# A small vision layer: attention product made transposed, and one product that gives both the token rows and the router logits

**Profile.** One profiled execution on the slowest core, in us unless ns is written; L12 is line 12 of the kernel. 1 busy time (PEld: TensorE's weight loads), 2 busy tenths in 40 slices (PEclk: granted clock), 3 DMA queues, 4 the chain that ended last, 5 costly groups with the idle time before them and its releaser, 6 DMA issues.

```text
span 184.0 us, 3008 instructions
## 1 busy us (share of the span) xinstructions
PE 171.9 (93%) x1093; PEld 154.9 (84%) x1093; DVE 74.1 (40%) x282; ACT 49.2 (27%) x141; POOL 38.7 (21%) x57
## 2 busy tenths in 40 slices
PE   7799999999999997899999999999999999999850
PEld 3477788857769996799999999999999999999720
DVE  0041784589781340223212412502402312347793
ACT  3000003958202211132032123113113123133273
POOL 6000373015057740040004004004004004012010
PEclk9999999999999999999999999999999999999997
DMA  6999999991018964990992496297298397452304
GB/s 128 337 413 338 407 382 372 380 368 47 0 31 248 418 265 121 377 347 19 345 353 75 139 388 236 61 418 265 72 409 280 81 417 260 130 147 64 110 17 115
DMA packets 14354, 43.16 MB, mean 235 GB/s; under 512 B 1967, under 2 KB 6386, under 8 KB 11138
## 3 DMA queue, kind: packets, MB, share of 16 engines
q1 hardware_dynamic: 13022, 40.40, 62.1%
q0 software_dynamic: 1216, 2.51, 4.2%
q10 hardware_dynamic: 100, 0.05, 0.1%
HBM read 32.59 MB, written 10.36 MB: 233 GB/s over the span
## 4 chain that ended last, share of the span: by engine, by line
PE 77%; DMA 6%; POOL 6%; DVE 4%; issue 3%; SPq 1%; ACT 1%; POOLq 0%; ACTq 0%; DVEq 0%
PE bank L782 34%; PE bank L871 15%; POOL x_rows L551 6%; PE bank L613 5%; PE bank L624 4%; PE bank L644 3%; DMA patch_sb<-patches 2%; DMA x_rows<-patch_sb,row_idx 2%; PE bank L889 2%; DMA xg<-x_rows 2%; PE bank L702 2%; PE bank L773 2%; PE bank L922 1%; PE bank L765 1%; PE bank L654 1%
## 5 line engine op out<-in xcount | busy, mean ns | idle before, releaser
L782 PE MATMUL bank<-xT,w_sb 128*128 128x208 f32 (+6 forms) x512 | 76.0, 307 | 0.9 <-DVE xT L1284 0.7
L782 PEld LDWEIGHTS bank<-xT,w_sb 128*128 128x128 f32 x512 | 73.8, 190 | 1.4 <-DVE xT L1284 0.9
L1393 DVE TENSOR_TENSOR hid<-gated,bank 128x208 f32<-128x208 f32 (+6 forms) x64 | 21.1, 330 | 73.3 <-ACT gated L1026 73.3
L871 PE MATMUL bank<-hid,w_sb 128*128 128x208 f32 (+5 forms) x224 | 34.6, 312 | 0.0
L1026 ACT ACTIVATE gated<-bank 128x208 f32<-128x208 f32 (+6 forms) x64 | 19.9, 311 | 53.8 <-PE bank L782 53.8
L871 PEld LDWEIGHTS bank<-hid,w_sb 128*128 128x128 f32 x224 | 33.2, 190 | 0.1
L563 POOL DMA_INDIRECT home_rows<-y_sb,home_idx x12 | 11.6, 966 | 76.8 <-ACT y_sb L1017 74.9
L613 PE MATMUL bank<-patch_sb,tok_w_sb 128*128 128x288 f32 x48 | 12.8, 420 | 1.1 <-DMA patch_sb<-patches 0.9
L613 PEld LDWEIGHTS bank<-patch_sb,tok_w_sb 128*128 128x128 f32 x48 | 9.2, 198 | 4.9 <-DMA patch_sb<-patches 2.6
L1007 ACT ACTIVATE yT<-bank 128x416 f32<-128x416 f32 (+5 forms) x7 | 3.2, 461 | 33.1 <-PE bank L871 33.1
L599 PE MATMUL bank<-warm_b 128*128 128x512 bf16 x23 | 8.1, 445 | 1.2 <-DVE warm_b L1080 1.2
(11 more groups left out here) (142 smaller groups left out, 162.6 us busy)
## 6 DMA issues: line engine op xcount, KB each, us to landing
w_sb<-w SPq DMA_DIRECT2D x24, 1024.0 KB, 7.2
x_rows<-blank SPq DMA_DIRECT2D x1, 5160.0 KB, 25.8
patch_sb<-patches SPq DMA_DIRECT2D x5, 288.0 KB, 5.2
home_rows<-y_sb SPq DMA_DIRECT2D x4, 320.0 KB, 9.8
patch_sb<-home_rows SPq DMA_DIRECT2D x5, 224.0 KB, 4.7
attn_w_sb<-attn_w SPq DMA_DIRECT2D x1, 1024.0 KB, 8.1
late_rows<-y_sb SPq DMA_DIRECT2D x2, 320.0 KB, 11.5
late_tok<-late_rows SPq DMA_DIRECT2D x5, 112.0 KB, 2.2
```

The costliest lines, as they stand in the source:

```text
L782: last = pe.matmul(bank[:, m % 4, which * SLOTS:which * SLOTS + width], w13_sb[:, par, which, c0:c0 + 128], x[:, k, 0:width], start=(k == ...
L871: last = pe.matmul(bank[:, 4, m * w:(m + 1) * w], w2_sb[:, par, t, m * 128:(m + 1) * 128], hid[:, t, 0:w], start=(t == 0), stop=(t == MT - 1))
L1393: dve.tensor_tensor(hid[:, m, 0:w], gated[:, m % 2, 0:w], bank[:, m % 4, SLOTS:SLOTS + w], ALU.mult).then_inc(s_hid, 1)
```

**Timings so far.**

- median of 3 runs: 186.39 us
- profiled execution, its own time: 185.92 us
- profiled execution, span: 184.0 us
- mean granted TensorE clock: 0.995
- TensorE matmul busy (PE): 171.9 us, 93%
- VectorE busy (DVE): 74.1 us, 40%
- ScalarE busy (ACT): 49.2 us, 27%
- GpSimd busy (POOL): 38.7 us, 21%
- gate and up products of the experts (L782): 76.0 us, 512 matmuls
- down products of experts 0 to 6 (L871): 34.6 us, 224 matmuls
- chain that ended last, by engine: PE 77%, DMA 6%, POOL 6%, DVE 4%, issue 3%

**Computes.**

```python
h = tok(x)                                            # patches @ W + b, class token, positions
h = _layernorm(h + softmax(causal(rope(h Wq + bq) rope(h Wk + bk)^T / 16)) (h Wv + bv) Wf^T + bf)
logits = h @ gate                                     # 256 x 8
w, selected = top_k(logits, 2); w = softmax(w)
out = sum over the two selected e of w_e * (silu(h W1_e) * (h W3_e)) W2_e    # 256 -> 1024 -> 256
h = _layernorm(h + out)
```

**Patch.** The probabilities are divided by their sums before they are transposed (VectorE for groups 0 and 1, GpSimd for the rest), and the attention product is made with d on the partitions. VectorE adds `hb`, which ScalarE makes once from `hT` and a bias column. A product with `[identity | router weights less their mean over d]` turns this sum into rows and gives logits that lack only the factor 1/std, which is put on the gap of the two chosen logits later. ScalarE normalises all six groups from PSUM. The transposes of `hT` and of the normalised rows, their copies and twelve of 23 warming matmuls go, and the orders of the engines are rearranged. The score is made with its sign turned, so that its minimum is the bias of the exponential.

```diff
-GROUP_WARM, ROUTE_WARM, SELECT_WARM = 1, 4, 3
+SELECT_WARM = 3
+GAP = 128
+BLOCK = GAP + 2 * E
+SCALED_BY_VECTOR = 2
...
+            sp.dma_start(gate_sb[:], gate).then_inc(s_gate, 16)
+            with nc.allow_non_contiguous_dma(reason="256 numbers, laid out one per partition"):
+                sp.dma_start(bf_col[:], bf.rearrange("(m p) -> p m", p=128)).then_inc(s_gate, 16)
             sp.dma_start(attn_w_sb[:], attn_w).then_inc(s_attn_w, 16)
-            sp.dma_start(gate_sb[:], gate).then_inc(s_bias, 16)
-            sp.dma_start(bf_rows[:], bf.partition_broadcast(GT)).then_inc(s_bias, 16)
...
         @block.gpsimd
...
-            for g in range(NG):
-                again(g)
+            for g in range(SCALED_BY_VECTOR, NG):
+                n = GROUP[g]
+                pool.wait_ge(s_prob_inv, g + 1)
+                pool.tensor_scalar(prob[0:n, g, 0:n], prob[0:n, g, 0:n], prob_inv[0:n, g:g + 1], None, ALU.mult).then_inc(s_share, 1)
+            for g in range(NG + 1):
+                if g < NG:
+                    shifts((g,), s_rstd, s_shift)
+                if g >= 1:
+                    again(g - 1)
...
         @block.tensor
...
+            def front_sums():
+
+                pe.wait_ge(s_gate, 32)
+                pe.wait_ge(s_unit, 1)
+                for k in range(DT):
+                    pe.matmul(bank[:, FRONT_BANK, 0:E], ones_f[:], gate_sb[:, k, :], start=(k == 0), stop=(k == DT - 1))
+                for m in range(DT):
+                    for k in range(DT):
+                        last = pe.matmul(bank[:, FRONT_BANK, E + m:E + m + 1], attn_w_sb[:, 3, k, m * 128:(m + 1) * 128],
+                                         vec[:, V_BV + k:V_BV + k + 1], start=(k == 0), stop=(k == DT - 1))
+                last.then_inc(s_gate_mm, 1)
...
+            def attention(g):
+
+                n = GROUP[g]
+                pe.wait_ge(s_probT, g + 1)
+                pe.wait_ge(s_v, g + 1 if g < 4 else NG)
+                if g in SCORE_BANK[1:]:
+                    pe.wait_ge(s_score, 2 * SCORE_BANK.index(g) + 2)
+                for m in range(DT):
+                    last = pe.matmul(turned(g)[:, m, :], v_sb[0:n, g, m * 128:(m + 1) * 128], probT[0:n, g % 2, 0:n], start=True, stop=True)
+                last.then_inc(s_attn_mm, 1)
+
+            def pre(g):
+
+                n = GROUP[g]
+                pe.wait_ge(s_preT, g + 1)
+                for k in range(DT):
+                    last = pe.matmul(bank[0:n, PRE_BANK[g], k * (GAP + E):(k + 1) * (GAP + E)], preT[:, g % 2, k, 0:n], unit[:, k, :],
+                                     start=True, stop=True)
+                last.then_inc(s_pre_mm, 1)
+
+            pe.wait_ge(s_attn_w, 16)
+            pe.wait_ge(s_hT, 1 + DT)
+            queries_keys(0, 0)
+            queries_keys(0, 1)
+            pe.wait_ge(s_hT, 1 + 2 * DT)
+            front_sums()
+            queries_keys(1, 0)
             pe.wait_ge(s_rope, 2)
             scores(0)
+            pe.wait_ge(s_bias_col, 1)
+            queries_keys(1, 1)
+            value_projection()
+            pe.wait_ge(s_cst, 16)
+            probs_transposed(0)
+            probs_transposed(1)
             pe.wait_ge(s_vf_w, 1)
             values(0)
             values(1)
-            pe.wait_ge(s_rope_mul, 4)
-            token_rows(0)
             pe.wait_ge(s_rope, 4)
             scores(1)
+            attention(0)
             scores(2)
-
-            def probs_transposed(g):
-                n = GROUP[g]
-                pe.wait_ge(s_prob, g + 1)
-                if g < 2:
-                    pe.wait_ge(s_score, 4 + 2 * g)
-                else:
-                    pe.wait_ge(s_probT, g - 1)
-                pe.transpose(bank[0:n, PROB_BANK[g % 2], 0:n], prob[0:n, g, 0:n], cst[0:n, C_ID:C_ID + n]).then_inc(s_probT_mm, 1)
-
-            def attention(g):
-
-                n = GROUP[g]
-                pe.wait_ge(s_probT, g + 1)
-                pe.wait_ge(s_v, g // 2 + 1)
-
-                if g >= 2:
-                    pe.wait_ge(s_pre, g - 1)
-                pe.matmul(bank[0:n, ATTN_BANK[g % 2], 0:D], probT[0:n, g % 2, 0:n], v_sb[0:n, g, :],
-                          start=True, stop=True).then_inc(s_attn_mm, 1)
-
-            def h1_transposed(g):
-                n = GROUP[g]
-                finished(pe, g, s_h1, s_h1_late)
-                if g < 2:
-                    pe.wait_ge(s_resid, 4 - 2 * g)
-                else:
-                    pe.wait_ge(s_h1T, g - 1)
-                for k in range(DT):
-                    last = pe.transpose(bank[:, H1T_BANK[g % 2], k * 128:k * 128 + n], h1[0:n, g, k * 128:(k + 1) * 128],
-                                        cst[0:n, C_ID:C_ID + n])
-                last.then_inc(s_h1T_mm, 1)
-
-            def logits(g):
-
-                b = 0 if g < BATCHES[1][0] else 1
-                n, c = GROUP[g], g - BATCHES[b][0]
-                pe.wait_ge(s_h1T, g + 1)
-                for k in range(DT):
-                    last = pe.matmul(bank[0:n, LOGIT_BANK[b], c * E:(c + 1) * E], h1T[:, g, k, 0:n], gate_sb[:, k, :],
-                                     start=(k == 0), stop=(k == DT - 1))
-                if g + 1 == BATCHES[b][1]:
-                    last.then_inc(s_logit_mm, 1)
+            attention(1)
+            values(2)
+            pe.wait_ge(s_unit, 2)
+            pre(0)
+            probs_transposed(2)
+            pre(1)
+            values(3)
+            attention(2)
+            probs_transposed(3)
+            values(4)
+            pre(2)
+            attention(3)
+            probs_transposed(4)
+            values(5)
+            pre(3)
+            probs_transposed(5)
+            attention(4)
+            attention(5)
...
-            for g in range(NG + 3):
-                if g + 2 < NG:
-                    probs_transposed(g + 2)
-                if g + 1 < NG:
-                    attention(g + 1)
-                if 2 <= g < 4:
-                    pe.wait_ge(s_resid, 6)
-                    keep_warm(GROUP_WARM, (7,))
...
-                if 3 <= g:
-                    h1_transposed(g - 3)
-                if 4 <= g:
...
-                    logits(g - 4)
-                    if g < SPLIT + 4:
-                        keep_warm(GROUP_WARM, (7,))
-            logits(NG - 1)
-            pe.wait_ge(s_pre, NG)
-
-            keep_warm(ROUTE_WARM, (2, 3, 4))
             ahead(0)
-            keep_warm(SELECT_WARM, (2, 3, 4))
-
+            pre(4)
+            pre(5)
             first_rows(range(SPLIT))
             pe.wait_ge(s_place, 1)
-            keep_warm(1, (1,))
+            keep_warm(1, (7,))
             ahead(1)
-            keep_warm(SELECT_WARM, (2, 3, 4))
+            keep_warm(SELECT_WARM, (7,))
...
         @block.scalar
...
+            def normalise_pre(g):
+
+                n = GROUP[g]
+                act.wait_ge(s_shift, g + 1)
+                act.wait_ge(s_logit, g + 1)
+                act.activation(in_two(h1[0:n, g, :]), pre_rows(g), ACT.Identity, scale=rstd[0:n, g:g + 1],
+                               bias=shift[0:n, g:g + 1]).then_inc(s_h1, 1)
+
+            for g in range(NG):
             for g in range(NG):
...
+                normalise_pre(g)
                 if g + 2 < NG:
+                    root(g + 2, s_mv, s_std)
...
         @block.vector
...
+            def front_in():
+
+                dve.wait_ge(s_gate_mm, 1)
+                dve.wait_ge(s_gate, 32)
+                dve.tensor_tensor(bias_col[:], bank[:, FRONT_BANK, E:E + DT], bf_col[:], ALU.add)
+                for k in range(DT):
+                    last = dve.scalar_tensor_tensor(out=centred[k], in0=bank[:, FRONT_BANK, 0:E], scalar=-1.0 / D, in1=gate_sb[:, k, :],
+                                                    op0=ALU.mult, op1=ALU.add)
+                last.then_inc(s_centred, 1)
+                dve.wait_ge(s_centred, 1)
+                dve.sem_inc(s_bias_col, 1)
+                dve.sem_inc(s_unit, 1)
...
+            def one_over_sum_scaled(g):
+                n = GROUP[g]
+                one_over_sum(g)
+                dve.wait_ge(s_prob_inv, g + 1)
+                dve.tensor_scalar(prob[0:n, g, 0:n], prob[0:n, g, 0:n], prob_inv[0:n, g:g + 1], None, ALU.mult).then_inc(s_scaled, 1)
+
+            rope(0, 0)
+            rope(0, 1)
+            front_in()
+            rope(1, 0)
+            masked(0)
+            masked(1)
+            rope(1, 1, lambda: one_over_sum_scaled(0))
+            one_over_sum_scaled(1)
+            dve.tensor_copy(h1_x2[:, :, HOME_COL:XW], tags[:, 1]).then_inc(s_tags, 1)
+            masked(2)
+            masked(3)
 
...
+            def turned_in(g):
 
                 n = GROUP[g]
                 dve.wait_ge(s_attn_mm, g + 1)
-                dve.wait_ge(s_prob_inv, g + 1)
-                dve.wait_ge(s_resid, g + 1)
-                dve.scalar_tensor_tensor(out=pre[0:n, g, :], in0=bank[0:n, ATTN_BANK[g % 2], 0:D], scalar=prob_inv[0:n, g:g + 1],
```

(182 more changed lines are left out.)

158 lines of the change are left out of this document (43 added, 115 removed).

**Forecast.** VectorE, feeding both paths, was taken as the bound: 3.0 us less work and 1.5 us fewer waits start the dispatch 4.5 us earlier, some 4.2 us reaching the end; 182.2 us predicted, range 179.6 to 185.2.

**Effect.** Run time went up by 3.0%.

The changed kernel is slower. Its median is 191.79 us over four executions (190.91 to 194.14), that of the kernel before 186.18 us; the ratio is 1.0303, with a 95% interval of 1.0246 to 1.036. The profiled execution of the changed kernel took 191.00 us, with a span of 189.2 us; before it was 185.92 and 184.0 us.

The account below looks back on a forecast made before the run.

Parts of the forecast that it names:

- The work taken from VectorE, 3.0 us: VectorE before the dispatch: cheaper additions and reductions, normalisations moved, bias row and negations gone, less added centring and scaling; 3.0 us less.
- the two divisions and the centring, put at 1.1 us: Work added to VectorE before the dispatch: centring and the scaling of two probability tiles, estimated at 1.1 us.
- I expect about 1.5 us of waits to vanish: VectorE before the dispatch: waits such as the 0.60 us before the places go, about 1.5 us in all.
- VectorE works nearly without a break from about 28 us on: Claim that VectorE, feeding both expert 0 and the dispatch, is almost always busy from about 28 us.
- The two routings run while the statistics are still made: Logits no longer wait for layer norm, transposes and copies, so routing overlaps the statistics; tied to about 1.5 us of waits vanishing.
- The dispatch was forecast at 47.7 us: GpSimd's twelve indirect DMAs were to start near 47.7 us instead of 52.17, 4.5 us earlier.
- The two paths: Expert 0's matmuls, and the dispatch feeding expert 1, which ends last by about 1.2 us; about equal after the change.
- The rival in which TensorE idles before the first selected rows and its clock falls: Expert 0 slower at first, plus later attention weights and longer GpSimd queue: 187.5 us; slower by over 1% had chance 0.06.
- The later landing of the attention weights: Part of the 187.5 us rival: attention weights land later behind the 256 scattered bias numbers; no separate size given.

**Why the prediction was wrong.**

The prediction was a gain of about 4 us, to 182.2 us; the kernel lost 5.6 us (191.79 against 186.18 us, ratio 1.0303). **The main cause of the loss is the order of VectorE's queue, made costlier by TensorE's clock; the gain never came, because the work saved on VectorE turned into waits.**

The loss first. The changed kernel routes the second batch of tokens first and makes the layer-norm statistics of groups 3 to 5 after it, all ahead of the first selection. That holds back both paths to the experts: the selection begins at 51.98 us instead of 47.76, and the dispatch, which needs the last normalised rows, at 54.55 instead of 52.17. TensorE is idle for 6.18 us in front of the selection, falls to 0.50 of its clock, and does the next twelve products in 4.53 us instead of 2.38. With selection and statistics put back ahead of the second routing, the dispatch was back at 52.52 us and the ratio fell to 1.0157; with 24 warming matmuls in the idle stretch and the order left, to 1.0198; with the order put back and eight warming matmuls, to 1.0033 (0.9987 to 1.0079). So the order is worth about 1.5%, the warming 1.1 to 1.2%, and both together the 2.7% that was to be explained. The intervals of the single repairs are about 1% wide to each side, so which of the two is larger isn't settled; that both together remove the loss is. The order stands first because it also opens the idle stretch in which the clock falls: put back, that stretch shrinks from 6.18 to 1.84 us. The twelve warming matmuls left out of the kernel before, with nothing else changed, cost 0.5% (1.0046, 1.0003 to 1.0089).

The gain: with both repairs and all of the changed arithmetic the kernel took 186.58 us beside 185.73 us, and not some 4 us less. Up to the end of the routings, statistics, first row index and first selection VectorE was then busy 22.98 us instead of 25.25 and idle 12.12 us instead of 8.95.

Point by point:

- **The work taken from VectorE, 3.0 us: right in kind, a third too large.** For the same work, from the first rotation to the first selection, it is busy 23.24 us instead of 25.25, 2.0 us less. The prices of the additions and the logit reductions (0.39 and 0.17 us) were right; the two divisions and the centring, put at 1.1 us, took 2.1.
- **"I expect about 1.5 us of waits to vanish": wrong, and the first step that failed.** VectorE's idle time over this work grew from 8.95 to 12.81 us. Old waits of 4.9 us did vanish, but new ones of 8.8 us came. The forecast held that VectorE works nearly without a break from about 28 us on, and so treated it as the bound; in the kernel before it was idle for 6.2 of the 23.2 us from 28.0 to 51.2. In the changed kernel it waited 4.1 us for square roots, instead of 1.0, which ScalarE has queued behind copies of values and probabilities (and behind a table load of 1.28 us, at 37.42 instead of 34.31), and 2.9 us at once for the second scores. Of these, only the part in front of the second scores was tried: with the two divisions on ScalarE it became 1.2 us shorter, and the ratio 1.0232. Which of the other waits would have to go for a gain is open.
- **"The two routings run while the statistics are still made": true in the source, and harmful. This is the step that turned no gain into a loss.** VectorE takes in the logits of the last group at 46.19 us; in the kernel before TensorE finished them at 46.24, so they come hardly earlier. Routing them first gained nothing for the selection or the dispatch and put three round trips VectorE, ScalarE, VectorE (1.1 to 1.2 us each) in front of both. The dispatch was forecast at 47.7 us by taking saved durations off; its last link (statistics, root, reciprocal, shift, normalising, copy) was never laid out for group 5. It ends at 53.6 us, and the dispatch starts at 54.55.
- **The two paths: named rightly, weighed rightly only for a gain.** The selection alone put back brought expert 0 forward by 4.84 us, and the ratio stayed at 1.0301: the dispatch started no earlier (54.77 us), TensorE waited 1.78 us for its rows, and a second fall of the clock took another 1.7 us.
- **The rival in which TensorE idles before the first selected rows and its clock falls: right as a mechanism, priced as unlikely and too low (187.5 us).** Slower by over 1% had a chance of 6 in 100. The diff alone showed that twelve warming matmuls go while VectorE's queue puts nine operations of statistics before the selection; the idle stretch could have been read from it. The later landing of the attention weights, in the same rival, did not happen: the products that need them begin at 16.99 us, 0.4 us earlier than before.

The Trainium skill, in "TensorE: Matmul & The Clock Gate", Part 1 (The HAM clock gate), says that TensorE's clock has two states, 1.2 and 2.4 GHz, chosen by how busy it has recently been. The changed kernel's trace agrees: the granted clock is 1.00 from 28 to 46 us, and 0.50 from 48 to 57 us after the last product ends at 46.16.

**What to carry to other kernels.**

When in-order queues bound a stretch, saved busy time is a gain only if it lies on the chain of the operation that releases the next stage; list what that operation really needs, and what merely stands before it in its queue. Where two paths meet nearly level, both must be followed to their end: a repair of one moved expert 0 by 4.84 us and the median time by nothing that could be seen. Warming matmuls belong to the idle stretches of the kernel they sit in, and have to be placed anew when the order changes.

**What the runs showed of the hardware that was not expected.**

- The clock fell without a long pause. In the kernel before, less its warming matmuls, it went to 0.57 in the microsecond from 46 to 47 us, when TensorE had been busy 0.82, 0.76, 1.00 and 0.90 us in the four from 43 to 47, in many small products with short gaps.
- How long it stays low differs: until about 57.6 us in the changed kernel (0.67 from 57 to 58), until about 60.5 us with the order put back, though TensorE was busy from 51 us on there.
- A VectorE division of 111x111 numbers (a product with the reciprocal) took 0.85 us twice, each time beginning 0.02 to 0.03 us after a GpSimd addition of 0.81 us and ending about 0.06 us after it, while a VectorE comparison of 111x208 numbers took 0.27 us with GpSimd idle (three in 0.80 us, in the kernel before). The same three comparisons took 1.05 us in the changed kernel, with GpSimd at work beside them. The division seems to have stood still until GpSimd was done; its time with GpSimd idle was not measured. The Trainium skill, in "GPSIMD Engine Reference", Specifications, says that GpSimd shares its SBUF interfaces with VectorE, with contention for VectorE instructions in a two-port mode or with two inputs from SBUF. The rows are in line with sharing; which of the two kinds the division is, no row shows.
